# First expert product issued one item ahead, on Gelu's release, with four Gelu buffers

**Profile.** One profiled execution on the slowest core, in us unless ns is written; L12 is line 12 of the kernel. 1 busy time (PEld: TensorE's weight loads), 2 busy tenths in 40 slices (PEclk: granted clock), 3 DMA queues, 4 the chain that ended last, 5 costly groups with the idle time before them and its releaser, 6 DMA issues.

```text
span 820.0 us, 17378 instructions
## 1 busy us (share of the span) xinstructions
PE 668.1 (81%) x7032; PEld 411.8 (50%) x7032; DVE 517.0 (63%) x1178; ACT 427.2 (52%) x761; POOL 256.7 (31%) x382
## 2 busy tenths in 40 slices
PE   0756895889889997989889987989889987995695
PEld 0444563456545563565546563555546554553342
DVE  6655257665867667656857676756867585455653
ACT  1233363566556655565556554575556654554342
POOL 1142525243430535052531534053512434012000
PEclk9995599799999999999999999999999999996698
DMA  6350205020510250121310250123210100100011
GB/s 172 85 121 1 43 8 118 1 43 15 112 40 2 44 125 2 40 43 46 80 40 2 44 124 2 40 44 76 50 40 18 30 5 15 26 2 1 11 30 39
DMA packets 6511, 36.48 MB, mean 44 GB/s; under 512 B 1248, under 2 KB 1824, under 8 KB 5536
## 3 DMA queue, kind: packets, MB, share of 16 engines
q1 hardware_dynamic: 5152, 28.96, 15.8%
q0 software_dynamic: 1280, 6.42, 3.3%
HBM read 21.19 MB, written 6.42 MB: 34 GB/s over the span
## 4 chain that ended last, share of the span: by engine, by line
PE 44%; DVE 21%; ACT 16%; POOL 11%; issue 6%; DMA 1%; SPq 0%; ACTq 0%; DVEq 0%; POOLq 0%
PE pz L1337 6%; POOL xp L440 5%; PE py L1317 4%; PE pc L1146 4%; ACT split L566 4%; DVE hg L998 4%; PE pt L1192 4%; PE pt L1107 3%; ACT hid L608 3%; PE pc L1180 3%; DVE xln L838 3%; PE pc L1317 3%; PE pc L1243 2%; POOL split_tok L459 2%; PE pb L1243 2%
## 5 line engine op out<-in xcount | busy, mean ns | idle before, releaser
L608 ACT ACTIVATE hid<-pz 128x392 f32<-128x392 f32 x256 | 125.8, 498 | 127.1 <-PE pz L1337 126.2
L1337 PE MATMUL pz<-split,w 128*128 128x392 f16 x512 | 132.5, 341 | 48.2 <-DVE hg L998 41.8
L459 POOL TENSOR_TENSOR split_tok<-xln,split_tok 98x512 f16<-98x512 f32 x64 | 83.1, 1320 | 107.8 <-ACT split_tok L557 107.6
L998 DVE TENSOR_TENSOR hg<-pb,hid 128x392 f32<-128x392 f32 x128 | 72.2, 564 | 60.1 <-ACT hid L608 58.6
L440 POOL TENSOR_TENSOR xp<-xf,xp 64x784 f16<-64x784 f32 x30 | 48.1, 1636 | 191.0 <-ACT xp L515 191.0
L998 DVE TENSOR_TENSOR hg<-pc,hid 128x392 f32<-128x392 f32 x128 | 72.2, 564 | 40.7 <-ACT hid L608 40.3
L1337 PEld LDWEIGHTS pz<-split,w 128*128 128x128 f16 x512 | 35.8, 100 | 102.7 <-DVE hg L998 80.4
L833 DVE TENSOR_REDUCE ss<-sq 98x8 f32<-98x512 f32 x64 | 43.5, 683 | 40.7 <-ACT sq L548 40.5
L452 POOL TENSOR_TENSOR res<-res,cg 128x392 f32<-128x392 f32 x32 | 34.2, 1081 | 106.8 <-DVE cg L923 106.8
L557 ACT ACTIVATE split_tok<-xln 98x512 f16<-98x512 f32 x64 | 39.5, 629 | 53.0 <-DVE xln L838 52.9
L576 ACT ACTIVATE expk<-pt 98x512 f32<-98x512 f32 x64 | 37.3, 596 | 49.7 <-PE pt L1192 49.7
(11 more groups left out here) (213 smaller groups left out, 1255.2 us busy)
## 6 DMA issues: line engine op xcount, KB each, us to landing
xf<-in_x SPq DMA_DIRECT2D x14, 784.0 KB, 8.8
res<-in_x SPq DMA_DIRECT2D x16, 392.0 KB, 10.8
out_y<-t POOLq DMA_DIRECT2D x16, 392.0 KB, 4.3
xs<-xp SPq DMA_DIRECT2D x8, 420.5 KB, 3.9
xs<-xp SPq DMA_DIRECT2D x8, 413.2 KB, 5.4
zsh<-zt SPq DMA_DIRECT2D x72, 12.7 KB
all<-in_pack SPq DMA_DIRECT2D x1, 907.5 KB, 10.5
xf<-in_x SPq DMA_DIRECT2D x2, 448.0 KB, 6.7
```

The source lines that it names most:

```text
L459: g.tensor_tensor(split_tok[:, t, C:P], xln[:, t, :], split_tok[:, t, 0:C], ALU.subtract).then_inc(done, 1)
L608: s.activation(hid[j % 2][:], pz[j % 2][:, 0:CK], ACT.Gelu, scale=1.0 / (TS * WS)).then_inc(h_act, 1)
L998: v.tensor_tensor(hg[j % 4][:], pw[j % 2][:, 0:CK], hid[j % 2][:], ALU.mult).then_inc(hg_ready, 1)
L1337: last = mm(pz[j % 2][:, 0:CK], w1_16[:, part, p, :], split2[m.par][:, o:o + CK], start=(part == 0), stop=(part == 1))
```

**Starting point.**

| | before |
|---|---|
| median of 3 runs | 821.19 us |
| the profiled execution's own time | 821.81 us |
| its span | 820.0 us |
| TensorE matmul busy | 668.1 us (81%) |
| VectorE busy | 517.0 us (63%) |
| ScalarE busy | 427.2 us (52%) |
| GpSimd busy | 256.7 us (31%) |
| chain that ended last | PE 44%, DVE 21%, ACT 16%, POOL 11%, issue 6% |
| L608 Gelu, 256 of them | 125.8 us busy; ScalarE idle before 127.1, of it 126.2 until a first product (L1337) |
| L1337 first product, 512 matmuls | 132.5 us busy; TensorE idle before 48.2 |

**Task.**

```python
x = x + conv3x3(gn(x), w) * sigmoid(conv3x3(relu(conv3x3(gn(x), se_w1)), se_w2))
t = to_tokens(x)                              # 8 images, 3136 tokens, 64 channels
t = t + attention(layernorm(t))               # 4 heads of 32, softmax of k over the tokens
n = layernorm(t)
probs = softmax(n @ router_w.T); keep the top 2 of 8, normalised -> combine
for e in range(8):
    h = gelu(n @ w1[e] + b1[e])               # 64 -> 64
    out += combine[:, e] * (h @ w2[e] + b2[e])
x = from_tokens(t + n + out)
```

**Change tried.** The first product of item `j + 1` is issued ahead of the selection of item `j`, and it waits for the Gelu of item `j - 1` (the last reader of its bank) in place of the multiply. The selection keeps its wait for the multiply of item `j - 2`. Items 0 and 1 of a chunk are issued at their own place. `hid` has four buffers in place of two.

```diff
-        hid = [sb(f"hid{i}", [P, CK]) for i in range(2)]
+        hid = [sb(f"hid{i}", [P, CK]) for i in range(4)]
...
-                    s.activation(hid[j % 2][:], pz[j % 2][:, 0:CK], ACT.Gelu,
+                    s.activation(hid[j % 4][:], pz[j % 2][:, 0:CK], ACT.Gelu,
...
-                    v.tensor_tensor(hg[j % 4][:], pw[j % 2][:, 0:CK], hid[j % 2][:], ALU.mult).then_inc(hg_ready, 1)
+                    v.tensor_tensor(hg[j % 4][:], pw[j % 2][:, 0:CK], hid[j % 4][:], ALU.mult).then_inc(hg_ready, 1)
...
+                def first(j):
+                    p, h = j // 2, j % 2
+                    o = h * HALF + ck * CK
+                    if ck > 0 or j >= 2:
+
+                        pe.wait_ge(h_act, (m.n * NCK + ck) * 2 * NP + j - 1)
+                    for part in range(2):
+                        last = mm(pz[h][:, 0:CK], w1_16[:, part, p, :], split2[m.par][:, o:o + CK],
+                                  start=(part == 0), stop=(part == 1))
+                    last.then_inc(h_mm, 1)
+
                 for j in range(2 * NP):
                     if j in between:
                         between[j]()
                     if m is None:
                         continue
                     p, h = j // 2, j % 2
-                    o = h * HALF + ck * CK
+                    if j < 2:
+                        first(j)
+                    if 1 <= j < 2 * NP - 1:
+                        first(j + 1)
                     if ck > 0 or j >= 2:
 
                         pe.wait_ge(hg_ready, (m.n * NCK + ck) * 2 * NP + j - 1)
-                    for part in range(2):
-                        last = mm(pz[j % 2][:, 0:CK], w1_16[:, part, p, :], split2[m.par][:, o:o + CK],
-                                  start=(part == 0), stop=(part == 1))
-                    last.then_inc(h_mm, 1)
...
                     for q in range(NQ):
-                        last = mm(pw[j % 2][:, q * TL:(q + 1) * TL], sel_sb[:, q, p, :],
+                        last = mm(pw[h][:, q * TL:(q + 1) * TL], sel_sb[:, q, p, :],
```

**Effect.** The edit saved 1.1% of the run time.

The changed kernel took 812.0 us (median of 4 runs, 811.71 to 812.55) against 821.51 us (820.11 to 822.48): a ratio of 0.9886, 95% interval 0.9869 to 0.9904, that is 9.5 us less. The profiled execution spans 810.4 us, against 820.0.

A forecast was written before the change was run, and what follows sets the result against it. The prediction took TensorE as the busiest engine, standing still for Gelu and the multiply. From 821.2 us it took 5.5 (drain) and 8 (six iterations): 807.7, say 808 us, range 800 to 816.

The forecast's parts named there:

- the drain: Final chunks, loop bare: 8.88 us per chunk against 7.7 us of TensorE work; five chunks at 1.1 save 5.5 us.
- six iterations: Iterations with a stage behind the convolution and a chunk 0: 1.3 us less in each, 8 us in all.
- the stage behind the convolution: Steady stage, TensorE busy 20.31 of 26.50 us: one Gelu (0.51) plus one product (0.45) less per iteration.
- chunk 0: Chunk 0 in each of six iterations: about 0.3 us less.
- the clock: Whole kernel: the clock may move the time either way; no size given.
- Taking the multiply out of the loop: Product, Gelu, multiply, product: issuing the next first product on Gelu's release removes the multiply, since only Gelu reads its bank.
- the 122.2 us: TensorE's idle time before the first product (line 1337) until a multiply had ended.
- The danger that was named: TensorE waits in order for a late Gelu, loses 2 us in each of six iterations, ends at 828 us; slower 0.05.
- a loop without a first product: Behind the convolution: layernorm work sits between multiplies, copies between Gelus, so not all the room can be had; no separate size.
- TensorE's own work: Per drain chunk: 8 first products of 0.33, 8 selections, 4 second products, an opening of about 0.5: 7.7 us.
- chunk 1: Chunk 1 yields nothing, since GpSimd's four low parts and the additions behind them end later.
- a few tenths for a late Gelu: Wait for Gelu now also ahead of the selection: costs a few tenths where Gelu is late, said to be taken off.

**Why the range held and the sum behind it did not.**

The forecast was 808 us, by 5.5 us from the drain (the last chunks, when only experts are left) and 8 us from six iterations: 0.96 us in the stage behind the convolution and 0.3 in chunk 0, each time. Measured were 812.0 us, 9.5 less than before. The main cause of the shortfall is a new collision of VectorE and GpSimd, which took 0.84 of the 1.05 us that each iteration had won behind the convolution.

That the range of 800 to 816 us held is in part luck. The gains that the traces show directly sum to 4.8 us, not 13.5: taken alone they lead to between 816 and 817 us, just outside the range. The rest lies in the clock and between executions, which the sum did not hold; the forecast said only that the clock may move the time either way.

**Taking the multiply out of the loop was right.** No first product waits for a multiply any more, and ScalarE's wait for first products fell from 126.2 to 84.7 us. With VectorE's second layernorm scaling moved ahead of an addition in both orders, this stage takes 26.90 us in the old order and 25.85 in the new: 1.05 us per iteration, where one Gelu (0.51) and one product (0.45), 0.96 us, had been forecast. The wait itself was read too large: the 122.2 us that TensorE was said to stand still for the multiply add matmuls and weight loads, which overlap; the matmuls alone waited 41.8 us. The sum did not use this figure. The danger that was named, that TensorE would be held by a late Gelu and lose 2 us per iteration, did not come: the stage got 0.21 us shorter.

**The step that failed: that all of this would reach the end of the stage.** The forecast saw that the layernorm's scalings on VectorE, ScalarE's copies, Gelu and multiply form a loop without a first product, and took its length as given. The change made it longer. At full clock the stage went from 27.38 to 27.17 us, 0.21 in place of 0.96. In the old order the second scaling started together with GpSimd's addition and took 0.67 us, while GpSimd's stretched to 1.69; in the new order GpSimd started 0.02 us ahead and the scaling took 1.68. From there the path runs through scaling, ScalarE's copy, Gelu and multiply, with no first product in it, so the delay stays. Moving only the scaling ahead of the addition gave the changed kernel 1.32 us per iteration at full clock (27.17 to 25.85) and the kernel before 0.48; the difference, 0.84 us, is what the collision takes, 5.0 us in six iterations. The trace of the changed kernel gives the same figure by itself: it is 0.64 us ahead at the first scaling and gains 0.41 behind the fourth, and it loses 0.02 between the first and the second and 0.82 between the second and the fourth. In time the changed kernel went from 812.0 to 800.15 us, ratio to the kernel before 0.9754 (0.9728 to 0.978).

The Trainium skill, SBUF — State Buffer, section "Who interferes with whom", says that a VectorE instruction with two inputs in SBUF contends with a GpSimd instruction that reads SBUF, and that the order of issue decides which of them waits. The traces agree: the stretch changed sides with the order of start (VectorE 0.67 and GpSimd 1.69 us, then 1.68 and 1.16). At the tie of the old order it was GpSimd that stretched.

**The drain was over-counted.** Forecast were 1.1 us in each of five chunks; the chunk starts moved from 8.88 to 8.55 us apart, 0.33, and the two last stages together gave 2.5 us. Two terms were off. TensorE's own work was put at 7.7 us (8.88 less 7.7 is 1.18, of which the sum used 1.1); with the last second product carried over the border the starts stood 8.28 apart with a Gelu wait of about 0.24 in it, which leaves about 8.0. The forecast counted all eight first products of a chunk at 0.33 us, but four of them took 0.44 or 0.45. And nothing is issued ahead across a chunk's border: the last multiply (0.27 us) and the first Gelu (0.24) are still waited for.

**Chunk 0 and chunk 1.** Chunk 0 was given 0.3 us and yielded 0.16 at full clock. The stretch from the keys through chunk 1 was said to yield nothing, and stayed at 26.6 us. The forecast says that a few tenths for a late Gelu were taken off, but no term of its sum shows them.

**The clock, which the sum did not hold.** In the profiles the lowered clock cost the six iterations 5.2 us before, 4.2 after, and 0.4 with the scaling moved. TensorE's granted clock fell from its 2.4 to its 1.2 GHz level (1.00 from 316 to 319 us, 0.50 from 320 to 326) where first products wait for Gelus, and these for the layernorm. In the changed kernel one first product and one selection run between a gap of 0.75 us and one of 1.82 us, and the first product behind the second gap takes 0.84 us in place of 0.51:

```profile
317.63 0.51 PE L1333 MATMUL pz<-split,w 128*128 128x392 f16 x2 [0.75 <-ACT hid L608]
317.98 0.34 PE L1354 MATMUL pb<-combT,all 128*128 128x98 f16 x4
320.13 0.84 PE L1333 MATMUL pz<-split,w 128*128 128x392 f16 x2 [1.82 <-ACT hid L608]
```

The same gaps stand in an iteration that stayed at full clock, so they alone do not decide it:

```profile
499.66 0.51 PE L1333 MATMUL pz<-split,w 128*128 128x392 f16 x2 [0.75 <-ACT hid L608]
...
502.15 0.51 PE L1333 MATMUL pz<-split,w 128*128 128x392 f16 x2 [1.82 <-ACT hid L608]
```

With the scaling moved the gap of 1.82 us is gone in the changed kernel, where the longest of this stretch is 1.31; the kernel before keeps one of 1.81 with the same move, and its profile lost 5.9 us to the clock. That fits, but no run tests it alone.

In four traces with the first product ahead behind the convolution, the chunk 0 that follows never slowed (24 of 24); in four with the old order there it did in 16 of 24, by 2.0 to 3.6 us a trace. In the old order the gap of 1.82 us ends 2.5 us before the end of the stage, in the new one 5.2 us before it; a fall of the clock that comes with the gap would reach into chunk 0 in the old order and end ahead of it in the new. The change thus seems to have a second gain of some 2 to 3 us, through the clock. This is an estimate from the lengths in these traces, and the link to the gap was not tested.

A further 3.4 us between the two profiles lie in the first image, before any expert runs, where the mean clock of one stage was 0.52 before and 0.77 after. That stage took 31.77 us before and 29.09 after, but 30.93 and 28.60 in two other kernels with the old order and 30.42 in another one with the new, so this belongs to the executions and not to the change.

**What stays open.** The direct gains sum to 4.8 us: 1.3 behind the convolution and 1.0 in chunk 0, both at full clock, and 2.5 in the two last stages, which ran at a partly lowered clock. A further 0.5 us between the two profiles in chunk 0 of the first image is not counted, since this chunk took 15.7 to 16.3 us in four traces with the old order in it and 15.7 to 16.0 in four with the new. The medians are 9.5 us apart. The first product ahead only behind the convolution gave 4.1 us, ahead everywhere else 1.3 (ratio 0.9984, 0.9966 to 1.0002), 5.4 in sum. The kernel before itself stood at 821.5, 820.5 and 819.1 us in three sets of runs. With the 2 to 3 us of chunk 0's clock, some 2 us remain, about what these three sets differ by; they were not settled. That the change's direct worth is near 5 us, and not the 13 that were forecast, is.

**What to carry to other kernels.**

When an engine is made to run ahead, list what VectorE and GpSimd will then start at the same moment: a shift of 0.02 us decided here which of them stretched by 1.0 us, and the one on the path lost. Where only one of two instructions that collide is on the path, let the other one wait. A wait taken out of a loop gives its time only in the items that the loop really chains; at the borders of the loop, where nothing is issued ahead, it stays. Price such a change on stages at full clock, and count the clock apart.

**What the runs showed that was not expected.**

A shift of 0.02 us between two instructions of two engines made 1.0 us of difference, the same in all six iterations. Moving VectorE's second scaling ahead of an addition was worth more on top of the change than the change itself: 11.9 us (812.0 to 800.15; 10.8 by the two ratios, as each was measured beside its own runs of the kernel before), where the same move alone gave the kernel before 4.6. Of the 11.9 us, 7.9 lie in the stage at full clock and 3.8 in a clock that no longer sank (4.2 to 0.4 us); the two together are 11.7.

The cost of a lowered clock in one and the same order moved from 5.2 to 9.1 us between two profiles (the kernel before, and the one that differs from it only in four Gelu buffers), which is as much as half of the effect under study. The Trainium skill, TensorE: Matmul & The Clock Gate, section "What's actually happening", says that the lowered level is TensorE's resting state and activity lifts it; the traces agree, in that the first image's stage ran at a mean granted clock of 0.52 and the convolutions at 1.00.
